# A one-core decoder kernel: layer statistics issued one attention group ahead, FP4 weight quantisation moved to the first phase

**Profiler page.** How to read it: one execution, slowest core, us unless ns; L and a number is a source line. 1 busy time by engine, 2 the same in 40 slices (tenths; PEclk the granted TensorE clock), 3 DMA queues, 4 the chain that set the end, 5 groups by cost and what they waited for, 6 DMA issues and landing times. The chain is left out here.

```text
span 2806.2 us, 41837 instructions
## 1 busy us (share of the span) xinstructions
PE 2307.5 (82%) x15458; PEld 1361.7 (49%) x15518; DVE 1951.4 (70%) x4986; ACT 1392.2 (50%) x2697; POOL 671.7 (24%) x844
## 2 busy tenths in 40 slices
PE   7897789978899677788778877888988799889777
PEld 4443345535455333445345444554555455555455
DVE  2754676687577987677856678677766786677687
ACT  4355343435434433334555567645764566656421
POOL 0010012000021011220023322334533444445222
PEclk9798899979999987899899888998999999989999
DMA  6545221202412112312121121312121222110100
GB/s 181 119 108 130 49 70 39 51 23 66 125 29 57 33 32 56 97 25 47 25 63 31 41 47 34 80 34 49 32 53 30 50 53 51 31 35 9 28 1 15
DMA packets 102670, 149.62 MB, mean 53 GB/s; under 512 B 11962, under 2 KB 90146, under 8 KB 95842
## 3 DMA queue, kind: packets, MB, share of 16 engines
q1 hardware_dynamic: 102466, 146.94, 22.5%
HBM read 97.88 MB, written 49.02 MB: 52 GB/s over the span
## 5 line engine op out<-in xcount | busy, mean ns | idle before, releaser
L1876 ACT ACTIVATE prob<-bank 128x512 f32<-128x512 f32 x576 | 323.8, 601 | 346.1 <-PE bank L973 187.9
L1914 ACT ACTIVATE prob<-prob 128x512 f32<-128x512 f32 x576 | 342.5, 632 | 130.1 <-DVE prob L1476 129.2
L1422 DVE CUSTOM_DVE_ANT_0 bank<-bank,mask_qk 128x128 f32<-128x128 f32 (+3 forms) x512 | 244.3, 505 | 94.5 <-PE bank L956 93.8
L2132 POOL TENSOR_TENSOR prob<-prob,Y 128x256 f32<-128x256 f32 (+1 forms) x320 | 213.0, 676 | 304.9 <-ACT prob L1914 301.2
L956 PE MATMUL bank<-operands 102*128 102x512 bf16 (+3 forms) x768 | 218.0, 358 | 74.6 <-DVE row_max L1422 14.0
L973 PE MATMUL bank<-operands 105*128 105x512 bf16 (+3 forms) x768 | 227.6, 344 | 32.4 <-DVE row_max L1426 9.8
L1193 PE MATMUL bank<-arena 128*128 128x256 f32 (+2 forms) x880 | 241.0, 399 | 8.9 <-ACT arena L2004 8.6
L1164 PE MATMUL bank<-arena 128*128 128x385 f32 (+2 forms) x576 | 225.1, 516 | 6.6 <-ACT arena L1811 3.4
L1476 DVE TENSOR_SCALAR prob<-bank 128x512 int32<-128x512 int32 x288 | 192.5, 681 | 45.8 <-PE bank L1043 45.1
L1043 PE MATMUL bank<-operands 96*128 96x512 bf16 (+3 forms) x768 | 190.7, 339 | 28.9 <-DVE arena L1640 9.4
L1249 PE MATMUL bank<-arena 128*128 128x352 f32 x512 | 187.8, 498 | 15.7 <-ACT arena L1811 11.0
(11 more groups left out here) (218 smaller groups left out, 4480.7 us busy)
## 6 DMA issues: line engine op xcount, KB each, us to landing
qk_dram<-qk_parts SPq DMA_DIRECT2D x128, 192.0 KB, 2.8
operands<-qk_dram SPq DMA_DIRECT2D x64, 384.0 KB
operands<-qk_dram SPq DMA_DIRECT2D x64, 256.0 KB
operands<-qk_dram SPq DMA_DIRECT2D x64, 128.0 KB
A_dram<-arena SPq DMA_DIRECT2D x48, 154.0 KB
VO_dram<-arena SPq DMA_DIRECT2D x48, 154.0 KB
arena<-A_dram SPq DMA_DIRECT2D x4, 1232.0 KB, 12.5
arena<-VO_dram SPq DMA_DIRECT2D x4, 1152.0 KB
```

Source lines behind the costliest of these rows:

```text
L1422: masked = e.tensor_tensor_reduce(bank[:, 0:width], bank[:, 0:width], mask_qk[:, HALF - width:HALF], 1.0, NEG, ALU.add, ALU.max, to)
L1876: e.activation(prob[number % NPROB][:, :], bank[:, :], ACT.Exp).then_inc(scalar_emptied, 1)
L1914: e.activation(pr, pr, ACT.Square, bias=EPS_POW / 2, scale=0.5).then_inc(squared, 1)
L2132: e.tensor_tensor(mine, mine, factors, ALU.mult).then_inc(diag_decayed, 1)
```

**Timings so far.**

| | before |
|---|---|
| median of 3 runs | 2806.18 us (2805.13 to 2812.7) |
| the profiled execution, its own time | 2807.52 us |
| span of the profile | 2806.2 us, 41837 instructions |
| PE (TensorE matmul) busy | 2307.5 us, 82% |
| PEld (weight load, overlaps PE) | 1361.7 us, 49% |
| DVE (VectorE) busy | 1951.4 us, 70% |
| ACT (ScalarE) busy | 1392.2 us, 50% |
| POOL (GpSimd) busy | 671.7 us, 24% |
| granted TensorE clock, mean share | 0.919 |

**Reference program.**

```python
def fp4_quant_dequant(w):
    wb = w.reshape(w.shape[:-1] + (w.shape[-1] // 16, 16))
    scale = jnp.maximum(jnp.max(jnp.abs(wb), axis=-1, keepdims=True) / 6.0, 1e-12)
    q = _GRID[jnp.searchsorted(_MID, jnp.abs(wb / scale))] * jnp.sign(wb) * scale
    return q.reshape(w.shape)

x = x + _L0_attn_ref(_layernorm(x), L0_attn_w_attn, L0_attn_w_proj)
x = x + _L0_xattn_ref(_layernorm(x), ctx_768, ...)
x = x + _L0_ffn_ref(_layernorm(x), ...)          # ternary weights
x = x + _L1_attn_ref(_layernorm(x), L1_attn_W)
x = x + _L1_xattn_ref(_layernorm(x), ctx_768, ...)
x = x + _L1_ffn_ref(_layernorm(x), ...)          # FP4 weights: w_gate, w_up 704x256, w_down 256x704
```

**Patch.**

`stats_a` (mean, variance and the reciprocal root for all eight tiles of a batch, on DVE) leaves the front, where a pause of the same cost stays, and is put into the list earlier: for batch 1 before the exponentials of group 0, for later first-layer fronts before the `values` at the end of a batch, for second-layer fronts one head group ahead. The FP4 weight steps are chained behind the ternary ones in the first phase, whose dense share of the merge grows by 43800; `PHASES` follows, and the first cross weights (`x_load`) of batch 2 are now issued within the FFN of batch 1. Some costs and merge limits change: `normalise` 300 to 345, `b_up` 560 to 487, `f_hscale` 348 to 261, the out projection ends at 0.60 instead of 0.80, `weights1` 14962 to 14969. In the last dense phase stages 0 and 1 trade places.

```diff
--- before.py
+++ after.py
@@ -106,7 +106,7 @@
 
 
 def front_steps(l, b):
-    yield ("stats_a", l, b), LN_COST
+    yield ("pause",), LN_COST
     for t in range(0, NT + 2, 2):
         if t < NT:
             yield ("norm_a", l, b, t), 0
@@ -198,7 +198,7 @@
             for kt in key_tiles(half, i):
                 yield ("pv", n, half, kt), 0
         yield ("out", n, half), 920
-        yield ("normalise", n, half), 300
+        yield ("normalise", n, half), 345
 
 
 def powers_steps(n):
@@ -247,10 +247,11 @@
         else:
             yield from exponentials_steps(n + g)
     if b + 1 < BATCH:
+        yield ("stats_a", *((0, b + 2) if b + 2 < BATCH else (1, 0))), 0
         yield from values_steps(0, b + 1)
         yield ("load", n + NG + 1), 0
         yield from merged((exponentials_steps(n + NG), EXPS, 0.0, 1.0), (maxima_steps(n + NG + 1), MAXIMA, 0.25, 0.85),
-                          (out_projection_steps(b), OUT, 0.10, 0.80))
+                          (out_projection_steps(b), OUT, 0.10, 0.60))
     else:
         yield ("load", n + NG), 0
         yield from values_steps(1, 0)
@@ -259,6 +260,7 @@
 
 def opening_steps():
     yield from merged((maxima_steps(0), MAXIMA, 0.40, 0.75), (values_steps(0, 0), VALUES, 0.0, 1.0))
+    yield ("stats_a", 0, 1), 0
     yield from merged((exponentials_steps(0), EXPS, 0.0, 1.0), (maxima_steps(1), MAXIMA, 0.0, 0.85))
 
 
@@ -268,6 +270,8 @@
         if g < NG - 1 or b < BATCH - 1:
             yield ("load", n + g + 1), 0
         beside = [(powers_steps(n + g), POWERS, 0.0, 1.0)]
+        if g == 0 and b < BATCH - 1:
+            yield ("stats_a", 1, b + 1), 0
         if g == 1 and b < BATCH - 1:
             beside.append((front_steps(1, b + 1), FRONT1, 0.0, 1.0))
         yield from merged(*beside)
@@ -358,10 +362,10 @@
             yield ("b_T", b, t), 150
         elif stage in (2, 3):
             yield ("b_gate", b, t, stage - 2), 487
-            yield ("b_up", b, t, stage - 2), 560
+            yield ("b_up", b, t, stage - 2), 487
             if stage == 3:
                 yield ("b_quant", b, t), 0
-                if t == NT - 1 and b >= 2:
+                if t == NT - 1 and b >= 1:
                     yield ("x_load", *((0, b + 1) if b + 1 < BATCH else (1, 0))), 0
         elif stage == 4:
             yield ("b_hT", b, t), 450
@@ -385,7 +389,7 @@
             yield ("f_gate", b, t, stage - 3), 3.40 * HALF1
             yield ("f_up", b, t, stage - 3), 3.40 * HALF1
             if stage == 4:
-                yield ("f_hscale", b, t), 348
+                yield ("f_hscale", b, t), 261
         elif stage == 5:
             for i in range(4):
                 yield ("f_hround", b, t, i), 310
@@ -419,13 +423,13 @@
                 yield ("b_load", b), 0
         else:
             yield from ffn(t, stage - 11)
-    if (l, b) in ((0, 0), (0, 1), (0, 2), (1, BATCH - 1)):
+    if (l, b) in ((0, 0), (0, 1), (1, BATCH - 1)):
         yield ("x_load", l, b), 0
     yield ("x_begin", l, b), START_COST
     if (l, b) == (1, 0):
         yield ("f_load", b), 0
     if last:
-        yield from staged(NT, ((0, 0), (1, 1), (2, 2), (5, 3), (3, 2), (6, 3), (4, 2), (10, 3), (11, 5), (17, 9), (14, 7), (16, 8), (18, 9), (12, 5), (15, 7), (13, 6)), pieces)
+        yield from staged(NT, ((1, 1), (0, 0), (2, 2), (5, 3), (3, 2), (6, 3), (4, 2), (10, 3), (11, 5), (17, 9), (14, 7), (16, 8), (18, 9), (12, 5), (15, 7), (13, 6)), pieces)
     elif l:
         yield from staged(NT, ((0, 0), (1, 1), (2, 2), (5, 3), (3, 2), (6, 3), (4, 2), (10, 4), (11, 9), (17, 13), (14, 11), (16, 12), (18, 13), (12, 9), (15, 11), (13, 10)), pieces)
     else:
@@ -442,19 +446,18 @@
     last0 = FRONT1 + VALUES + (NG - 1) * EXPS + (NG - 2) * MAXIMA + OUT
     round1 = FRONT1 + VALUES + NG * POWERS
     opening = VALUES + EXPS + 2 * MAXIMA
-    cross0, cross1, weights0, weights1, weights_fp4, ffn0, ffn1 = 78000, 48000, 58000, 14962, 43800, 47000, 94000
+    cross0, cross1, weights0, weights1, weights_fp4, ffn0, ffn1 = 78000, 48000, 58000, 14969, 43800, 47000, 94000
     phases = [(chained(opening_steps(), first_layer_steps(0)), opening + round0,
-               chained(fold_steps(0, 3), ternary_steps()), weights0 - 3 * FOLD)]
+               chained(fold_steps(0, 3), ternary_steps(), fp4_weight_steps()), weights0 - 3 * FOLD + weights_fp4)]
     for b in range(1, BATCH):
         phases.append((first_layer_steps(b), round0 if b < BATCH - 1 else last0,
                        dense_steps(0, b - 1), cross0 + ffn0))
     phases[1] = (*phases[1][:2], chained(phases[1][2], fold_steps(1)), phases[1][3] + weights1)
-    phases[2] = (*phases[2][:2], chained(phases[2][2], fp4_weight_steps()), phases[2][3] + weights_fp4)
     phases.append((second_layer_steps(0), round1, dense_steps(0, BATCH - 1), cross0 + ffn0))
     for b in range(1, BATCH):
         if b < BATCH - 1:
             phases.append((second_layer_steps(b), round1, dense_steps(1, b - 1), cross1 + ffn1))
-    order = [step for step, _ in merged((front_steps(0, 0), FRONT0, 0.0, 1.0), (fold_steps(0, 0, 3), 3 * FOLD, 0.0, 1.0))]
+    order = [("stats_a", 0, 0)] + [step for step, _ in merged((front_steps(0, 0), FRONT0, 0.0, 1.0), (fold_steps(0, 0, 3), 3 * FOLD, 0.0, 1.0))]
     order += [("load", 0), ("load", 1)] + [step for step, _ in fold_steps(0, 3, 3)]
     for attention, cost_a, other, cost_b in phases:
         order += [step for step, _ in merged((attention, cost_a, 0.0, 1.0), (other, cost_b, 0.0, 1.0))]
@@ -742,8 +745,8 @@
         def front(l, b):
             return l * BATCH + b
 
-        PHASES = [("fold", 0), ("tern",)] + [(k, 0, b) for b in range(1) for k in ("cross", "ffn")]
-        PHASES += [("fold", 1)] + [(k, 0, 1) for k in ("cross", "ffn")] + [("fp4w",)]
+        PHASES = [("fold", 0), ("tern",), ("fp4w",)] + [(k, 0, b) for b in range(1) for k in ("cross", "ffn")]
+        PHASES += [("fold", 1)] + [(k, 0, 1) for k in ("cross", "ffn")]
         PHASES += [(k, 0, b) for b in (2, 3) for k in ("cross", "ffn")]
         PHASES += [(k, 1, b) for b in range(BATCH - 1) for k in ("cross", "ffn")]
         PHASES += [("cross", 1, BATCH - 1), ("ffn", 1, BATCH - 1)]
```

**Outcome.** Change in run time: +0.19%.

The changed kernel takes 2810.89 us (median of 20 runs, 2803.96 to 2820.5), the kernel before 2807.66 us on the same chips. The ratio is 1.0019, with a 95% interval of 1.0010 to 1.0028: 5 us slower by that ratio (the medians lie 3 us apart), where 25 us less were forecast and the range ended at 2803. The span of the profiled execution is 2811.2 us.

The account below looks back on a forecast made before the run. The prediction took PE to bound the kernel nearly everywhere, its in-order queue held up by transposes waiting for VectorE. Its terms, -25 + 6 - 6 = -25 us, gave 2781 us, with a range of 2756 to 2803.

Parts of the forecast that it names:

- The statistics hold the front up, so 25 of the 40.6 us are won: In seven of eight fronts, taking the statistics out of VectorE's chain ahead of the norms saves 25 of PE's 40.6 us wait.
- 6 us given back elsewhere: At the statistics' new places, VectorE does the same work and pushes back row maxima and evictions, costing 6 us.
- The FP4 work fits in the first phase's holes, for 6 us net: Leaving 1040 to 1200 us saves some 14 us; most added work fits first-phase holes, for a net gain of 6 us.
- strongest way to end slower: Statistics stall PE through late row maxima, FP4 chain blocks first-phase maxima: nothing won, 15 us lost, 2821 us; slower 0.07.

**Why the prediction was wrong.**

It forecast 25 us less from three terms: 25 us won of PE's wait for the fronts' normalised tiles, 6 us given back by the statistics elsewhere, 6 us won by the FP4 weights. The kernel became 5 us slower by the ratio of 1.0019 (2810.89 against 2807.66 us). The main cause is that neither piece of work costs less where it was put: the FP4 steps moved alone make the kernel 13 us slower, the statistics moved alone 16 us. The changed step costs, for which the forecast had no term, win back some 10 us; beside them and the moved FP4 steps the statistics' move costs 2 us and not 16, which leaves 5.

**"The statistics hold the front up, so 25 of the 40.6 us are won" was the step that failed.** One front was read, with a wait of 10.3 us, and there the norms started the moment the statistics ended. But VectorE had done two blocks of statistics in a row, the dense work's from 1124.8 us and the front's from 1130.5 us, and only the second was moved. One other front was like it (8.9 us). A further 8.1 us of the 40.6 stand in the last dense phase, behind a block that the change leaves in place, and in three of layer 1's fronts the statistics had ended 8 to 18 us before the norms, so something else released them. Leaving the statistics out of seven fronts altogether brought the wait for normalised tiles from 40.6 to 29.1 us: 11.5 us were theirs, about one block in each of two fronts. The wait named the last releaser of a queue, and the forecast took that for what would be saved.

**Part of what was freed was then lost to the next wait.** With the statistics moved, or left out, PE ran into the load of the cross weights, which it waited for 19.1 or 18.2 us instead of 1.6: the statistics' wait had been hiding that of the load. One block took VectorE 5.8 us (1130.5 to 1136.3 us in one front), seven of them 41; leaving them out won 24. Which waits made up that gain was not traced in full.

**"6 us given back elsewhere" was too small by far for the move alone.** The blocks cost 24 us where they stood and 40 us in their new places with nothing else changed. Set ahead of a layer-1 attention's start, a block of 5.8 us stands in VectorE's queue before work that PE needs at once: PE's wait for the first squares of an attention rose from 3.1 to 16.5 us. What the blocks cost that were set ahead of the values was not read apart. In the whole change the move cost 2 us, not distinguishable from none: against the same kernel with the statistics left in the front, the norms' wait fell from 49.7 to 32.0 us, the first squares' rose from 4.0 to 17.3 and the cross weights' from none to 7.5, so 17.7 us were won and 20.8 lost. That the cross weights of batch 2 are loaded earlier there, with 7.5 us of such waits instead of 19.1, may be why the move costs less than the 16 us that it costs alone; it fits the waits but was not run by itself.

**"The FP4 work fits in the first phase's holes, for 6 us net" had the wrong sign.** The price was taken from busy shares: 14 us of excess idle between 1040 and 1200 us, 140 idle us of VectorE in the first phase. The stretch was ill chosen: ScalarE emptied the last FP4 transposes at 1107 us, and 11.5 us of the idle time in it were the front's wait for the norms, which the first term had counted already. Left out, the FP4 steps turned out to cost 50 us in the third phase, and 63 us in the first. The holes were not free time: the first phase folds weights, stores them and loads others, and to make room those steps were packed: PE reached the ternary weights' scale at 293 us before and at 212 us in the changed kernel. An empty stretch of the same cost, with no FP4 step at all, cost 27 us: the scalar engine then sat 16.6 us on a fold's store to HBM, and PE 10.9 us behind it. The other 36 us went with the FP4 steps themselves. The forecast had not counted the packing. Whether the steps by themselves are cheaper in the first phase stays open, because the third phase's 50 us hold whatever packing cost there.

**Named, but under-priced.** That the statistics would stall PE as long in their new place, and the FP4 steps win nothing, was the forecast's strongest way to end slower, put at 2821 us. Each move alone lost about that much (2821.71 us with the statistics moved, 2817.56 us with the FP4 steps moved); that the first of these meets the 2821 us is luck, because that price was meant for both together. The whole change, at 2810.89 us, ended within 0.3% of before, for which the chance was 0.11. At their destinations the one move had been priced from busy shares and the other from no row.

**What to carry to other kernels.**

A wait that ends with X is not the price of X: price a piece of work by leaving it out once (here 24 us for statistics that a 40.6 us wait seemed to charge), and look for the load or the buffer that becomes the next wait. In a list of steps that every engine walks in order, moving work earlier also moves or squeezes its neighbours; price the squeeze with an empty stretch of the same cost (27 us here, where 6 us were to be won). Idle shares of a phase are holes only if the work ahead of them can run faster; here it met a store and a load that did not.

**What the runs showed of the hardware.**

In this kernel a long stall of PE costs more than its own length, because the granted clock is lower behind it. The front at 1137 us in the kernel before shows it by stretch (clock in the third column from the end):

```profile
1115.00:1128.00 13.00, 10.91 (x107) 5.39 (x104) 8.29 (x34) 8.11 (x16) 0.00 (x0) 1.00 0.37 77
1128.00:1138.00 10.00, 0.87 (x4) 0.71 (x4) 9.11 (x49) 0.75 (x2) 0.00 (x0) 0.58 0.99 271
1138.00:1150.00 12.00, 10.20 (x35) 5.26 (x34) 3.35 (x9) 3.71 (x7) 2.09 (x3) 0.50 0.39 128
1150.00:1170.00 20.00, 19.31 (x91) 10.96 (x90) 11.04 (x18) 6.72 (x13) 6.09 (x6) 1.00 0.10 20
```

PE was nearly idle for 10 us; the granted clock went from 1.00 (2.4 GHz) to 0.50 (1.2 GHz), stayed there for the next 12 us although PE was busy for 10.2 of them, and was full again after that. The front's transposes took 391 ns each, where the median of such transposes over the run is 273 ns. The Trainium skill, in the page "TensorE: Matmul & The Clock Gate" (Part 1: The HAM clock gate), states that the throttled clock is the default and that activity releases it; the rows agree. The 12 us at half clock behind the stall were no term of the forecast.
